# Silu by ScalarE, two rotary queues, carried norms, and a long convolution with inputs shifted by transfers

## The diff under test

- Learning stage: ScalarE computes Silu itself, for both layouts of the hidden layer, where VectorE multiplied `1 + tanh(h/2)` with h. The factors of 2 and 4 kept in the constants go. VectorE takes the error ahead of the derivative, `hb` is followed by the wait for the W2 update, and the short pass is written out instead of run in loops.
- Rotary stage: the rope table is the first transfer. Both norms are applied by ScalarE. Keys are sent by SyncE's queue, queries by ScalarE's.
- Carried norms: each stage (but the attention's) computes the front of block 0 of the next one, from `M.X`, before its last tail; the turned block is left in a PSUM bank that all stages share.
- Long convolution: z is computed once, by two matmuls of 128 columns. Eight transfers within SBUF write its four shifted copies. The output matmuls of a block come between the two halves of the next one's convolution, and buffers are doubled.

```diff
 # carried norms (class Front, and the same in every stage that has one)
+    def carried_dve(self, dve):
+        dve.sem_inc(self.norm.var, 1)
+        dve.sem_inc(self.norm.done, 1)
+    def carried_pool(self, pool):
+        pool.sem_inc(self.norm.inv, 1)
+    def carried_pe(self, pe):
+        pe.sem_inc(self.turned, 1)
...
-                front.pe(pe, M, 0)
+                front.carried_pe(pe)
...
-                front.dve(dve, M, own, 0)
+                front.carried_dve(dve)
...
 # rotary_qkv
+                sp.dma_start(rope[:, :, :], M.rope_in).then_inc(s_rope, 16)
                 for x, (dst, row) in enumerate(((M.KT, 1), (M.QT, 0))):
...
-                sp.dma_start(rope[:, :, :], M.rope_in).then_inc(s_rope, 16)
...
+                    if more:
+                        outer_apply(i + 1)
...
+                    high(i, 1)
+                    if more:
+                        inner_apply(i + 1)
+                    middle(i, 0)
+                    middle(i, 1)
+                    if more:
                         begin(i + 1)
+                    act.wait_ge(s_mid, 2 * i + 1)
+                    act.wait_ge(s_lo, 2 * i + 1)
+                    for j, n in enumerate(QTERMS):
+                        for e in range(2):
+                            act.dma_start(M.QT[SLOT * e + D * j:SLOT * e + D * j + D, :, cols(i)],
+                                          part[SLOT * e:SLOT * e + SLOT, i % 2, 0, n, :]).then_inc(M.s_ld[i], 16)
...
-                dve.wait_ge(s_rope, 16)
                 for i in range(NB):
                     more = i + 1 < NB
                     conv(i)
                     if more:
                         outer.stats(dve, M, own, x_tile(i + 1))
+                    if i == 0:
+                        dve.wait_ge(s_rope, 16)
                     rotate(i, 0)
                     rotate(i, 1)
...
 # long_conv
+            @block.sync
+            def _(sp):
+                for i in range(NB):
+                    sp.wait_ge(s_flat, 2 * i + 2)
+                    if i >= 2:
+                        sp.wait_ge(s_cP, 2 * (i - 1))
+                    for half in range(2):
+                        for a in range(4):
+                            sp.dma_start(z[i % 2][32 * a:32 * a + 32, half * 4:half * 4 + 4, :],
+                                         flat[i % 2][:, half, HIST - PADW - a:HIST + BL - a]).then_inc(s_z[i], 16)
...
-                    for n in groups:
-                        if n >= 2:
-                            pe.wait_ge(s_z, i * G + n - 1)
-                        for a in range(4):
-                            last = pe.matmul(zP[n % 2][32 * a:32 * a + 32, :], M.w("c_in", 32 * n, 32),
-                                             front.hT[:, 3 - a:3 - a + BL], start=True, stop=True)
-                        last.then_inc(s_zP, 1)
+                    for half in range(2):
+                        pe.matmul(zP[half][:, :], M.w("c_in", half * P, P), front.hT[:, :], start=True, stop=True).then_inc(s_zP, 1)
...
+                for i in range(NB):
+                    front.pe(pe, M, i + 1)
+                    if i + 1 < NB:
+                        inputs(i + 1)
+                    conv(i, 0)
+                    if i > 0:
+                        output(i - 1)
+                    conv(i, 1)
+                output(NB - 1)
...
 # learn, ScalarE
-                    act.activation(tT[:, :], b_(hTP), ACT.Tanh, scale=0.5).then_inc(s_tT, 1)
+                    act.activation(s.ae[:, 0, :], b_(hTP), ACT.Silu).then_inc(s_aT, 1)
                 act.wait_ge(s_hP, s.n + 1)
                 act.activation(tt[:, :], b_(hP), ACT.Tanh, scale=0.5).then_inc(s_tt, 1)
+                act.activation(A2[:, s.p, :], b_(hP), ACT.Silu).then_inc(s_A, 1)
...
 # learn, VectorE
-                dve.wait_ge(s_tT, s.n + 1)
-                dve.scalar_tensor_tensor(aT, tT[:, :], 1.0, hb[:, :] if s.first else b_(hTP), ALU.add, ALU.mult).then_inc(s_aT, 1)
-                dve.wait_ge(s_tt, s.n + 1)
-                dve.scalar_tensor_tensor(A2[:, s.p, :], tt[:, :], 1.0, b_(hP), ALU.add, ALU.mult).then_inc(s_A, 1)
-
+                dve.wait_ge(s_o, s.n + 1)
+                dve.scalar_tensor_tensor(eT, b_(oP), GS, bv[:, :], ALU.mult, ALU.add).then_inc(s_e, 1)
                 dve.wait_ge(s_A, s.n + 1)
-                dve.scalar_tensor_tensor(w[:, :], tt[:, :], 1.0, A2[:, s.p, :], ALU.subtract, ALU.mult).then_inc(s_w, 1)
-                dve.wait_ge(s_o, s.n + 1)
-                if s.first:
-                    dve.wait_ge(s_bv, c0 + c + 1)
-                dve.scalar_tensor_tensor(eT, b_(oP), GS, bv[:, :], ALU.mult, ALU.add).then_inc(s_e, 1)
+                dve.scalar_tensor_tensor(w[:, :], A2[:, s.p, :], 1.0, tt[:, :], ALU.subtract, ALU.mult).then_inc(s_w, 1)
...
 # learn, the short pass of all engines
+            if NI == QUICK:
+                for c in range(NCH):
+                    body(c)
+            else:
+                with eng.Fori(0, NCH) as c:
+                    body(c)
```

More of the change, by code:

```diff
@@ L181, in apply @@
             dve.wait_ge(self.turned, after)
-        self.norm.apply(dve, own, lambda j: M.X[:, i * TB + j, :], i)
+        self.norm.apply(dve, own, self.tile(M, i), i)
         dve.sem_inc(self.norm.done, 1)
@@ L669, in _, with middle @@
+                def middle(i, x):
+                    act.wait_ge(s_rest, 2 * i + x + 1)
+                    act.copy(part[:, i % 2, x, 1, :], rest[:, x, :]).then_inc(s_mid, 1)
+                outer_apply(0)
+                inner_apply(0)
                 begin(0)
                 for i in range(NB):
+                    more = i + 1 < NB
+                    if more:
+                        outer_apply(i + 1)
                     if i >= 2:
                         act.wait_ge(M.s_ld[i - 2], N_LD)
[L673 to L682, removed]
@@ L704, in _, with inner_stats @@
                 own = Chain(dve, own_dve)
[L706 to L715, removed]
+                def inner_stats(i):
+                    dve.wait_ge(outer.done, i + 1)
+                    inner.stats(dve, M, own, u_tile(i))
                 def conv(i):
@@ L1457, in body @@
                                 inner.stats(dve, M, own, u_tile(i + 1))
+                            if e == 2 and c == 2 and not more:
+                                coming.stats(dve, M, own, 0)
+                            if e == 3 and c == 0 and not more:
+                                coming.apply(dve, M, own, 0)
                             if e == 3 and c == 0 and more:
@@ L1537, in body @@
-                def body(i, more):
-                    inputs(i, range(2, G))
-                    for half in range(2):
[L1540 to L1550, removed]
+                    if i > 0:
+                        pe.wait_ge(s_flat, 2 * i)
@@ new lines, in inputs, with conv @@
+                    for half in range(2):
+                        pe.matmul(zP[half][:, :], M.w("c_in", half * P, P), front.hT[:, :], start=True, stop=True).then_inc(s_zP, 1)
+                def conv(i, half):
+                    if half == 0:
+                        pe.wait_ge(s_z[i], 128)
+                        if i >= 2:
+                            pe.wait_ge(s_ga, 2 * (i - 1))
+                    for m in range(8):
+                        for n in range(4):
+                            last = pe.matmul(cP[i % 2][half][32 * n:32 * n + 32, :], taps[:, (half * 4 + n) * 8 + m, :],
+                                             z[i % 2][:, half * 4 + n, PADW - 4 * m:PADW - 4 * m + BL],
+                                             start=(m == 0), stop=(m == 7), skip_group_check=True)
+                    last.then_inc(s_cP, 1)
@@ L1563, in _ @@
                 act.activation(hb[:, 0:1], M.w("c_ba"), ACT.Copy, scale=0.5).then_inc(s_set, 1)
                 act.activation(hb[:, 1:2], M.w("c_bb"), ACT.Copy, scale=0.5).then_inc(s_set, 1)
[L1565 to L1571, removed]
-                                       bias=M.w("c_inb", n, 1)).then_inc(s_z, 1)
+                inputs(0)
@@ L1573, in body @@
+                act.wait_ge(s_set, 3)
+                for i in range(NB):
+                    if i + 1 < NB:
+                        inputs(i + 1)
                     for half in range(2):
                         act.wait_ge(s_cP, i * 2 + half + 1)
-                        act.activation(th[:, half, :], cP[half][:, :], ACT.Tanh, scale=0.5, bias=hb[:, half:half + 1]).then_inc(s_th, 1)
-                    if more:
-                        act.wait_ge(s_hist, i + 1)
-                        front.act(act, i + 1)
-                        act.wait_ge(s_keep, i + 2)
@@ L1617, in _ @@
-                blocks(pool, body)
+                pool.memset(flat[0][:, :, 0:HIST], 0.0).then_inc(s_zero, 1)
+                front.carried_pool(pool)
+                front.pool(pool, M, 1)
+                for i in range(NB):
+                    if i + 2 <= NB:
+                        front.pool(pool, M, i + 2)
```

(31 more changed lines are left out.)

338 lines of the change are left out of this document (173 added, 165 removed).

## The program it belongs to

```python
# layer 1, its attention: a depthwise convolution of 3 taps, then rotary q and k
q = q * cos + _rotate_half(q) * sin
k = k * cos + _rotate_half(k) * sin
# layer 2: long convolution, K = 32 taps, causal, per channel
z = einsum('bth,eh->bet', x, w_in) + b_in[None, :, None]        # 256 channels
ca = causal_dw_conv(z[:, :128], w_a, b_a); cb = causal_dw_conv(z[:, 128:], w_b, b_b)
cat = concatenate([ca * sigmoid(cb), cb * sigmoid(ca)], axis=1)
y = einsum('bet,he->bth', cat, w_out) + b_out
# layer 6: a two-layer network learns from each position in turn, then answers
mlp = lambda params, h: silu(h @ W1 + b1) @ W2 + b2
loss = mean((mlp(params, k_t) - v_t) ** 2)
params = params - LR * grad(loss)      # scanned over the 2048 positions
y = mlp(params, x @ W_Q)
```

## The kernel as it stood

| | before |
|---|---|
| median of three runs | 1903.46 us |
| the profiled execution: time, span in its profile | 1902.73 us, 1901.0 us |
| PE (TensorE) busy | 1300.9 us, 68% |
| DVE (VectorE) busy | 1165.5 us, 61% |
| ACT (ScalarE) busy | 589.9 us, 31% |
| POOL (GpSimd) busy | 338.4 us, 18% |
| mean granted TensorE clock, share of full speed | 0.832 |
| long convolution, from one block's first conv matmul to the next one's | 26.8 us |
| learning stage, first to last step | 1475 to 1801 us |

### One profiled run, no edit

One profiled execution on the slowest core, in us unless ns is written; L12 is line 12 of the kernel. 1 busy time (PEld: TensorE's weight loads), 2 busy tenths in 40 slices (PEclk: granted clock), 3 DMA queues, 4 the chain that ended last, 5 costly groups with the idle time before them and its releaser, 6 DMA issues. The chain is left out here.

```text
span 1901.0 us, 26102 instructions
## 1 busy us (share of the span) xinstructions
PE 1300.9 (68%) x8946; PEld 750.1 (39%) x8946; DVE 1165.5 (61%) x2770; ACT 589.9 (31%) x1295; POOL 338.4 (18%) x390
## 2 busy tenths in 40 slices
PE   1332242789989976799969753577644888888757
PEld 0111121223333322466633332244433677777625
DVE  6888374899999910254433278668565666666544
ACT  1111010468877886122212120011112222222122
POOL 4555110000000000000001022233211222322311
PEclk9955565889999999699989877698857888888869
DMA  3000544000000001000000000000000000000000
GB/s 122 0 1 0 89 55 78 2 2 2 3 2 2 2 2 38 31 1 0 1 1 0 1 1 0 1 1 0 1 0 0 1 0 0 0 0 0 0 1 22
DMA packets 12714, 21.80 MB, mean 11 GB/s; under 512 B 1105, under 2 KB 11666, under 8 KB 12050
## 3 DMA queue, kind: packets, MB, share of 16 engines
q1 hardware_dynamic: 12626, 20.67, 5.0%
HBM read 13.12 MB, written 1.05 MB: 7 GB/s over the span
## 5 line engine op out<-in xcount | busy, mean ns | idle before, releaser
L1198 DVE TENSOR_REDUCE l1b_max_parts<-l1b_ringA 128x2 f32<-128x1024 f32 (+4 forms) x288 | 315.7, 1158 | 22.6 <-PE l1b_ringA L1036 14.8
L1148 ACT ACTIVATE l1b_probs<-l1b_ringB 128x512 f32<-128x512 f32 x384 | 208.4, 595 | 54.5 <-PE l1b_ringB L1065 50.0
L1127 PE MATMUL l1b_oP<-l1b_probs,l_v_ones 128*32 128x256 f32 (+2 forms) x2176 | 165.4, 394 | 6.7 <-ACT l1b_probs L1158 1.4
L161 PE MATMUL l_front_bank<-weights,l_front_out 128*128 128x128 f32 x96 | 21.5, 365 | 139.1 <-DVEq L183 81.8
L470 POOL TENSOR_TENSOR l_prod<-l_pr,l_qkv 128x2048 f32<-128x2048 f32 x16 | 86.2, 5388 | 71.2 <-ACT l_pr L425 71.2
L1465 DVE TENSOR_TENSOR l1d_act<-l1d_silu,l1d_vP 128x512 f32<-128x512 f32 x64 | 43.7, 687 | 76.2 <-ACT l1d_silu L1395 74.8
L1065 PE MATMUL l1b_ringB<-l_qT,l_kT 64*128 64x512 bf16 x384 | 77.0, 397 | 19.0 <-ACT l1b_probs L1148 15.1
L1036 PE MATMUL l1b_ringA<-l_kT,l_qT 64*128 64x512 bf16 x384 | 76.8, 409 | 12.2 <-DVE l1b_max_parts L1198 10.4
L1127 PEld LDWEIGHTS l1b_oP<-l1b_probs,l_v_ones 128*32 128x32 f32 x2176 | 48.3, 109 | 72.1 <-ACT l1b_probs L1148 39.0
L2611 ACT COPY l6b_E<-l6b_etP 128x128 f32<-128x128 f32 x80 | 21.2, 265 | 172.0 <-PE l6b_etP L2573 172.0
L1395 ACT ACTIVATE l1d_silu<-l1d_gP 128x512 f32<-128x512 f32 x64 | 38.2, 597 | 114.1 <-PE l1d_vP L1366 114.1
(11 more groups left out here) (414 smaller groups left out, 3008.4 us busy)
## 6 DMA issues: line engine op xcount, KB each, us to landing
l_kT<-l_parts SPq DMA_DIRECT2D x48, 64.0 KB
l_qT<-l_parts SPq DMA_DIRECT2D x48, 64.0 KB
weights<-in_w_dram SPq DMA_DIRECT2D x1, 2759.0 KB, 11.9
l1a_rope<-in_rope_dram SPq DMA_DIRECT2D x1, 2048.0 KB
l_expert_weights<-in_experts_w_dram SPq DMA_DIRECT2D x1, 2048.0 KB, 7.6
l_kT<-in_pads_dram SPq DMA_DIRECT2D x2, 512.0 KB, 9.4
l_qT<-in_pads_dram SPq DMA_DIRECT2D x2, 512.0 KB, 17.6
l_expert_weights<-in_experts_w_dram SPq DMA_DIRECT2D x1, 1024.0 KB, 9.6
```

The source lines that it names most:

```text
L1127: last = pe.matmul(oP[32 * j:32 * j + 32, a:b], M.Vg[:, kt, g * GH + j, :], PT[:, kt % TB, j, a:b], start=kt == 0, stop=kt == TB * qc + TB ...
L1148: last = act.activation(PT[:, k % TB, 2 * p + e, :], src[:, :], ACT.Exp, scale=scale)
L1198: dve.tensor_reduce(dst, src, AX.X, ALU.max).then_inc(s_max, 1)
```

## On the chip

Change in run time: -4.7%.

| | kernel before | kernel after |
|---|---|---|
| median (range) | 1901.22 us (1898.23 to 1904.16), 4 runs | 1812.37 us (1800.8 to 1819.92), 4 runs |
| ratio, 95% interval | 1 | 0.9527 [0.9473, 0.9582] |
| profiled execution, its span | 1902.73, 1901.0 us | 1819.92, 1817.9 us |
| mean granted TensorE clock | 0.832 | 0.855 |
| instructions | 26102 | 24579 |

The account below looks back on a forecast made before the run. The prediction held that no single engine bounds the kernel and priced four places where a chain of waits ends last: rotary 18, long convolution 14, carried norms 25, learning 34 us. The sum, 91 us, gave 1812 us, range 1772 to 1852.

Parts of the forecast that it names:

- the other three parts: Rotary stage, long convolution and carried norms: 18, 14 net and 25 us of gain claimed, beside 34 for learning.
- 16 x (1.4 + 3 x 0.2): Learning: 16 chunks, each saving 1.4 us at its head and 0.2 in three steps; with a little more, 34 us.
- 12 for the rope: Rotary stage: rope table first, its wait moved behind the first convolution; 12 us of VectorE's 14.6 us idle time saved.
- 4 for a second queue: Rotary stage: twelve 64 KB issues take 8.0 us in one queue; keys and queries in two save about 4 us.
- 2 for ScalarE's part: Rotary stage: norm applications moved to ScalarE save about 4 us, half taken back by ScalarE's own issues.
- 14 us net forecast: Long convolution: 20 to 21 us of TensorE work a block against 26.8, less the first block's copy wait; net 14 us.
- the 13 to 16 us forecast: Long convolution: estimated copy time a block, about 2.2 MB for the first, with larger rows faster than 96 GB/s.
- 25 us forecast for five boundaries: Stage boundaries: 5 us from first statistics to turned block moves into the stage before; five beside the convolution's own, 25 us.
- The route to slower: Learning: ScalarE reloads a table at each Tanh/Silu turn, 160 loads of 1.28 us, about 2017 us; chance 3%.

## Looking back

### Why the prediction was right in the total and wrong in its terms

The forecast of 1812 us met the measured 1812.37, by errors that cancel, which is luck: the learning passes gave 51.6 us where 34 was forecast, while the other three parts gave about 32 us in the profiled execution where 57 was forecast.

**The main cause of the gain is the learning passes of the test-time MLP**, 51.6 of the 83.1 us between the two profiled executions: from the first gradient G to the last they took 319.9 us before and 268.3 after. A chunk has five steps, each ending with a G; its head runs from the last G of the chunk before to its own first. With Silu alone undone (Tanh on ScalarE and VectorE's multiply again) the learning grows from 268.3 to 301.2 us and the kernel to 1846.3 us: Silu is worth 32.9 us (8.9 in the heads, 8.6 in the second steps, 10.2 in the third and fourth, 5.2 in the fifth). With the chunks' loops back it does not change (268.2 us). With VectorE's wait for its own update of W2 put back on top of the loops it grows by 9.0 us. The remaining 9.7 us appear in neither comparison, and they are net of a loss in the last step that is told below; no run undid both together, so whether they are the clock's answer to the two, or something else, stays open.

**Learning, the step that failed: 16 x (1.4 + 3 x 0.2).** The head gained 1.62 us where 1.4 was forecast, but not as forecast: 0.6 of the 1.4 were to come from the loop's turn, and the loops put back cost nothing. Silu gave 0.59 us of the 1.62, the wait for W2 0.28, and 0.75 is in no comparison. The gain of a later step was 0.32 us, not 0.2. The step that was missed altogether is the second one of each chunk: it took 4.13 us before and 2.85 after, 20.5 us in all. It was long because TensorE's granted clock was low there: 0.60 of full speed in a second step of the kernel before, 1.00 in the third step right behind it, and 0.98 in a second step after (the two levels are 1.2 and 2.4 GHz). With five matmuls that nothing reads put into TensorE's idle time at the head of every chunk of the kernel before, the mean granted clock of the learning was 1.00 instead of 0.83, the second step took 3.16 us like its neighbours, the head shrank by 1.07 us, and the learning was 31.6 us shorter. TensorE had two pauses in the head ahead of that step, 1.31 us behind the chunk's first product and 0.94 us behind the transpose of its biased copy; that filling them gives the full clock back shows where it was lost. The Trainium skill, "TensorE: Matmul & The Clock Gate", Part 1, says that a gate sets the array's clock by how busy TensorE has lately been, at one of two levels; the run with the filled pauses agrees. A forecast that takes the idle time from the rows and leaves the clock alone counts a shorter pause once; here it counted twice. Silu is not what brought most of the clock back: with Silu undone the first of the two pauses was 0.67 us in the chunk looked at, as after, the mean clock 0.90, as after, and the second step 3.39 us, much nearer to after than to before.

**The last step's loss, which the forecast put at nothing.** It took 2.92 us before and 3.14 after, although Silu takes 0.32 us off it as off the others: 0.54 us a chunk, 8.7 us in all, were lost. In the kernel after, VectorE's z (a factor of the gradient) starts 0.08 us behind a subtraction of GpSimd and takes 0.79 us, where it took 0.28 before and started 0.17 us ahead of it. With Silu undone z still takes 0.79 us, 0.09 us behind the subtraction, and the last step 3.46 us. So the faster chain is not the cause. Both kernels have VectorE take the error ahead of the derivative, and the error releases the subtraction; the rows point to that order, but no run changed it, or moved the subtraction, by itself. The Trainium skill, "SBUF — State Buffer", section "SBUF: two separate sides", says that VectorE and GpSimd share a pair of ports, which one of them holds for a whole instruction; the 0.79 us agrees with such a hold, but it isn't shown here.

**Rotary stage, 18 us forecast: 12 for the rope, 4 for a second queue, 2 for ScalarE's part.** The first came out near: with the rope table first, the first convolution starts 13.4 us sooner, and the attention's first matmul 13.3 us sooner; no run put the table back alone. The second was wrong in kind. With two queues the last groups of twelve query issues took 16 to 17 us instead of 8, the keys' queue issued for 73 us without a pause, and the cast that feeds them waited 18.4 us for its buffer; with all in one queue again the 96 issues took 70.9 us instead of 73.9, the attention's first matmul came 2.2 us sooner still (308.0) and the kernel took 1811.7 us against 1812.4. The attention began 1.5 to 1.6 us behind the last issue in all three kernels, so issuing did set its start, but two queues together issued no faster than one. They also moved less: 64 GB/s against 77 in the same 75 us, at a DMA share of 0.57 and 0.56. Why the flow is slower with two queues is not shown. The Trainium skill, "DMA: Bandwidth & Descriptors", section "Issuing engines are not separate DMA queues", says that transfers issued by several engines run on the same 16 DMA engines, and that only the time to issue is saved; over the stage as a whole not even that was saved here. The third term did not help the stage's end either: VectorE's blocks are 17.0 us apart instead of 19 to 22, but the last two blocks end up waiting for the transfers. And there was a cost that the forecast did not see: with more keys and queries still under way when the attention starts, the small transfers of its row maxima came late, and TensorE waited for them 8.7 us in the profiled execution (0 with one queue). Five profiled kernels with the same two-queue code show 2.9 to 8.7 us of it, and 744.6 to 754.1 us from the first layer's end to the last update of x in layer 1, against 759.3 before and 743.0 with one queue. The gain is therefore 5 to 15 us as the execution falls. The runs of one kernel spread by 8 to 19 us with two queues and by 2.1 us with one, which points to the same cause.

**Long convolution, 14 us net forecast: wrong in size.** It is worth 2.3 us (stage 120.3 us against 122.6 with the old convolution in the new surroundings); the stage's other 4.8 us belong to the norm. The blocks came out as said, 19.0, 21.5 and 20.2 us against 26.8, but there are three such gains and not four: with its output one block late, the last block took 18.3 us up to its last convolution matmul where it took 13.9 before. From the first convolution matmul to the end 14.8 us were saved. Against that, the convolution of block 0 began 12.5 us later in the stage, 24.8 us behind its first input matmul where the old one began 10.0 us behind; TensorE stood idle for 14.6 us of that, waiting for the copies. That price was near the 13 to 16 us forecast; the saving of later blocks was the term mis-sized.

**Carried norms, 25 us forecast for five boundaries: right in kind, 19.5 measured.** The five gave 3.8, 6.5, 2.5, 4.8 and 4.9 us, minus 3.0 in the test-time MLP's end, where the next stage's norm now stands in front of the last tail (9.1 us between the last two updates of x there, 6 for the earlier ones). The operations that moved are not free; where the stage before has no idle time at its end, part of them stays. No run undid the carried norms; the 19.5 us are differences between two profiled executions, and one of the stages, the surprise memory, took 177.2 to 181.1 us in the five other kernels that carry the norms.

**The route to slower did not happen.** Silu and Tanh alternate more than 160 times, and the three table loads of before in the experts' stage (1.28 us each) and the one at the start are all that there is after.

### What to carry to other kernels

Look for equal steps of unequal length before you price a chain. A step that took 4.1 us where its twins took 3.2 was the clock's here, and the pauses ahead of it cost twice; matmuls put into the pauses tested that in one run. When an operation is moved ahead of another, look at which engine it releases: as the rows have it, the error taken earlier let GpSimd start ahead of z, and the last step grew. A second queue can slow the flow: here 64 against 77 GB/s, at the same share of the DMA engines, so that share did not tell; run it with one queue too, and look at who needs small transfers next. For work taken from TensorE in exchange for copies, price the first block on its own, from its first input to its first result, since later blocks hide their copies and that one can't.

### What the runs showed of the hardware that was not expected

- TensorE, busy 271 of 326 us in the learning, still ran at a mean granted clock of 0.83; five matmuls put into the two pauses of each chunk, 1.31 and 0.94 us, made it 1.00 and saved 31.6 us.
- Twelve issues of 64 KB take 8 to 11 us with one queue active, and the last groups of twelve 16 to 17 us with two. Together the two move less: 64 against 77 GB/s from 235 to 310 us, and 70 GB/s still from 310 to 330 us where one queue has 27 left. The share of the DMA engines was 0.56 to 0.58 at 64, 70 and 77 GB/s alike.
- The turn of the loop cost nothing that can be seen (268.2 against 268.3 us); in front of its wait for its own last update VectorE stood idle 0.48 to 0.57 us, which lengthened the head by 0.28 us on average.
- A VectorE operation that takes 0.28 us took 0.79 us when it started 0.08 us behind a 0.72 us subtraction of GpSimd.
- ScalarE changed between Silu and Tanh without a table load, while the experts' Silu has three loads of 1.28 us, in both kernels.
